# Contracting the norm-gate matmuls of a vision-transformer block over 128 partitions in place of 64

### What does this kernel compute?

```python
def _L0_attn_ref(x, Wq, Wk, Wv, Wo, q_scale, k_scale):
    q = jax.nn.silu(x @ Wq.T); k = jax.nn.silu(x @ Wk.T); v = jax.nn.silu(x @ Wv.T)
    ...  # 16 heads of 16 features
    r_q = jnp.linalg.norm(q, axis=-1, keepdims=True)
    r_k = jnp.linalg.norm(k, axis=-1, keepdims=True)
    q_dir = q / (r_q + EPS)
    k_dir = k / (r_k + EPS)
    scores = jnp.einsum('bhnd,bhmd->bhnm', q_dir, k_dir)
    scores = scores * (r_q * q_scale) * (swap(r_k) * k_scale)
    ...  # causal mask, softmax, probs @ v
    return out @ Wo.T

h = concatenate([cls_tok, patches(x) @ W + b])        # 64 images, 197 tokens, 256 features
h = h + _L0_attn_ref(_layernorm(h), ...)
h = h + _L0_ffn_ref(_layernorm(h), ...)               # relu squared, five spiking steps
```

### What does the change do?

`hcols` and `g_sb` grow from 64 to 128 partitions. The rows of `hcols` from 64 on are zero and come with the constant from memory; the rows of `g_sb` from 64 on are zeroed once at the start, through a block of zeros that VectorE fills and copies. The gate still writes the 64 rows that carry data. No instruction is added inside the loop, and the line of the g matmuls is the same: since it takes all partitions of both tiles, each now contracts over 128. The buffers of `P` and the table of positions are the same in both kernels.

```diff
-        hcols = sb("hcols", [4 * HEADS, 4, 2 * P], F32R)
+        hcols = sb("hcols", [P, 4, 2 * P], F32R)
...
-        g_sb = sb("g_sb", [4 * HEADS, QCOLS], F32R)
+        g_sb = sb("g_sb", [P, QCOLS], F32R)
...
-        hcolsf = th[0:4 * HEADS, :, 0:2 * P]
+        hcolsf = th[:, :, 0:2 * P]
+        zerosf = cn[:, 1, 0:QCOLS]
...
             dve.memset(p2[:, :, PCOLS:], 0.0)
+            dve.memset(zerosf, 0.0).then_inc(s_zero, 1)
...
             dve.tensor_copy(hcols[:, :, :], hcolsf)
+            dve.wait_ge(s_zero, 2)
+            dve.tensor_copy(g_sb[:, :], zerosf)
...
-                pool.tensor_tensor(g_sb[:, :], nwr, r2, ALU.mult).then_inc(s_rn, 1)
+                pool.tensor_tensor(g_sb[0:4 * HEADS, :], nwr, r2, ALU.mult).then_inc(s_rn, 1)
...
-    head_cols = np.zeros((4 * HEADS, 4, 2 * P), f)
+    head_cols = np.zeros((P, 4, 2 * P), f)
```

### Where does the old version spend its time?

One profiled execution on the slowest core, in us unless ns is written; L12 is line 12 of the kernel. 1 busy time (PEld: TensorE's weight loads), 2 busy tenths in 40 slices (PEclk: granted clock), 3 DMA queues, 4 the chain that ended last, 5 costly groups with the idle time before them and its releaser, 6 DMA issues.

```text
span 2167.8 us, 54998 instructions
## 1 busy us (share of the span) xinstructions
PE 2029.6 (94%) x18304; PEld 1553.3 (72%) x18304; DVE 1813.6 (84%) x7360; ACT 1456.3 (67%) x4001; POOL 1049.8 (48%) x2374
## 2 busy tenths in 40 slices
PE   4789999999999999999999999999999999999886
PEld 3567777777777777777777777777777777777664
DVE  4578888888888888888888888888888888888873
ACT  2367767677766767777666777766777666677651
POOL 1434554455455545545455554544554544555421
PEclk7679999999999999999999999999999999999998
DMA  3222221122222212222111222211222221121200
GB/s 131 79 58 69 77 77 54 42 69 68 76 77 60 60 47 66 76 77 77 54 54 58 66 77 76 77 54 38 69 71 76 77 57 52 58 66 54 54 10 15
DMA packets 74504, 138.34 MB, mean 64 GB/s; under 512 B 14576, under 2 KB 65392, under 8 KB 70000
## 3 DMA queue, kind: packets, MB, share of 16 engines
q1 hardware_dynamic: 74224, 134.82, 21.2%
HBM read 43.20 MB, written 12.91 MB: 26 GB/s over the span
## 4 chain that ended last, share of the span: by engine, by line
PE 78%; DVE 13%; ACT 4%; issue 3%; POOL 1%; DMA 0%; SPq 0%; ACTq 0%; DVEq 0%
PE bankD L622 15%; PE bankD L440 12%; PE bankD L595 5%; PE bankT L554 4%; PE bankD L610 4%; PE bankT L552 3%; PE bankS L531 3%; PE bankD L611 3%; PE bankD L612 3%; PE bankD L484 3%; DVE p L863 2%; PE bankD L485 2%; PE bankD L486 2%; DVE st L809 2%; PE bankT L550 2%
## 5 line engine op out<-in xcount | busy, mean ns | idle before, releaser
L745 ACT ACTIVATE p<-bankT 128x266 f16<-128x266 f32 x1024 | 394.7, 390 | 389.1 <-PE bankT L554 365.8
L863 DVE TENSOR_TENSOR p<-bankT,p 128x266 f16<-128x266 f32 x1024 | 417.3, 425 | 67.5 <-ACT bankT L748 64.1
L852 DVE CUSTOM_DVE_ANT_0 bankS<-bankS,rowmask 128x197 f32<-128x197 f32 x1024 | 409.2, 400 | 0.0
L748 ACT ACTIVATE bankT<-bankT 128x266 f32<-128x266 f32 x1024 | 390.1, 388 | 0.0
L622 PE MATMUL bankD<-hs,wproj 128*128 128x394 f32 x1024 | 373.7, 498 | 0.0
L1009 POOL TENSOR_TENSOR hs<-rr 128x394 f32<-128x394 f32 x256 | 213.6, 844 | 206.3 <-ACT rr L763 206.2
L848 DVE CUSTOM_DVE_ANT_0 bankS<-bankS,rowmask 69x69 f32<-69x69 f32 x1024 | 237.5, 232 | 90.1 <-PE bankS L531 78.5
L440 PE MATMUL bankD<-x_sb,wtok 128*128 128x392 f32 x768 | 289.6, 509 | 8.7 <-DMA btok<-b_tok 8.7
L554 PE MATMUL bankT<-keymask,eyeb 128*128 128x197 bf16 x1024 | 257.1, 252 | 0.0
L552 PE MATMUL bankT<-qst,kst 99*128 99x197 bf16 x1024 | 256.0, 251 | 0.0
L622 PEld LDWEIGHTS bankD<-hs,wproj 128*128 128x128 f32 x1024 | 180.3, 190 | 92.2
(11 more groups left out here) (130 smaller groups left out, 6322.6 us busy)
## 6 DMA issues: line engine op xcount, KB each, us to landing
qst<-part SPq DMA_DIRECT2D x192, 197.0 KB, 3.3
kst<-part SPq DMA_DIRECT2D x192, 197.0 KB, 2.9
x_sb<-x_t SPq DMA_DIRECT2D x32, 1176.0 KB, 5.4
out_t<-rr SPq DMA_DIRECT2D x32, 394.0 KB, 3.3
qst<-mp SPq DMA_DIRECT2D x192, 6.2 KB, 1.9
hs<-w_fc SPq DMA_DIRECT2D x1, 1024.0 KB, 10.0
wproj<-w_proj SPq DMA_DIRECT2D x1, 1024.0 KB, 11.8
wtok<-w_tok SPq DMA_DIRECT2D x1, 768.0 KB, 4.3
```

Of the source, the lines that this page charges most:

```text
L745: act.activation(p1[:, (SLOTS * p + n) % 3, 0:PCOLS], psum_of("st", n, p)[:, 0:PCOLS], ACT.Exp)
L748: act.activation(psum_of("st", n, p)[:, 0:PCOLS], psum_of("st", n, p)[:, 0:PCOLS], ACT.Exp).then_inc(s_p1, 1)
L852: dve.tensor_tensor_reduce(out=tail, in0=tail, in1=rowmask[:, TAIL:PCOLS], scale=1.0, scalar=2 * NEG, op0=ALU.add, op1=ALU.max, accum_out= ...
L863: dve.tensor_tensor(p2[:, (SLOTS * p + n) % 3, 0:PCOLS], psum_of("st", n, p)[:, 0:PCOLS], p1[:, (SLOTS * p + n) % 3, 0:PCOLS], ALU.subtrac ...
```

### How fast was the old version?

| What | Value |
|---|---|
| Time, median of 3 runs | 2160.96 us (2159.35 to 2167.76) |
| Profiled execution, its own time | 2169.69 us |
| Span of the profile | 2167.8 us |
| TensorE (PE) busy | 2029.6 us, 94% |
| VectorE (DVE) busy | 1813.6 us, 84% |
| ScalarE (ACT) busy | 1456.3 us, 67% |
| GpSimd (POOL) busy | 1049.8 us, 48% |
| g matmuls (L518) | 256 in the kernel, 8 for each pair |
| Chain that ended last | PE 78%, DVE 13%, ACT 4%, issue 3% |
| Mean granted TensorE clock | 0.966 of full speed |

### What was expected?

TensorE, busy 94% of the span, was taken to bound the kernel. Savings of 0.54 us a pair, 17 us over 32 pairs, were cut to 13 to 15 by waits; with about 1 us start-up added: 2147 us, range 2138 to 2157.

### Did it help?

The kernel needs nearly the same time, 0.41% less.

The changed kernel takes 2153.68 us (median of 8 runs, 2151.72 to 2155.0) against 2161.93 us before (median of 8, 2158.33 to 2167.76), a ratio of 0.9959 with a 95% interval of 0.9945 to 0.9973: 8.3 us or 0.4% faster. The forecast was 2147 us with a range of 2138 to 2157. The time lies in the range; the gain is 8 us where 14 were forecast, and it did not come from where the forecast put it. The forecast gave its larger chance, 0.64, to a gain of over 0.5%, and that did not come.

The account below looks back on a forecast made before the run.

Parts of the forecast that it names:

- Step one of the prediction: At the first four g matmuls of a pair: TensorE stops when operand height changes to 64 partitions and back, 0.35 us.
- Step two: g matmuls with 128 partitions: 198 columns each take about 0.09 us, scaled from 0.12 us for 256 columns.
- Step three: Per pair: 0.35 us from the first four g matmuls plus 0.19 from the last two, 0.54 us, 17 over 32 pairs.
- The allowance for the start: Start-up: a constant twice as large, a fill and a copy add about 1 us, a guess.
- The counter-case: g matmuls: height does not matter, stops belong to fp32r operands or semaphores, only start-up is left; about 2163 us.

### Why was the prediction right on the direction and the range, and wrong on the cause?

**The main cause.** The gain of 8.3 us (ratio 0.9959) is the granted clock of TensorE, not shorter work on the path. In the profiled executions, time at half clock added up over the whole span is 150 us before and 116 us after. What 33 us at half clock lose is half of it, 17 us; two periods of the changed kernel that were 1.0 us longer at full clock take 2 us back, and the two spans differ by 14.7 us. The profiled execution of the kernel before was its slowest. Over all timed executions the mean clock is 0.968 before (48) and 0.973 after (8), and 0.005 of 2160 us is 11 us, an estimate that the rounding of the clock makes uncertain by 1 or 2 us, for a measured gain of 8.3 us. The undisturbed period between pairs gives 1 us in all, from 63.36 to 63.33 us. Everything hangs on the height of the g matmuls: with all else of the change kept and 64 partitions in them, the kernel took 2163.29 us, a ratio of 0.9994 to before. With 96 partitions in place of 128 the ratio was 0.9959 again.

**It comes in two places, and not from every pair.** With 128 partitions in the first three pairs alone the ratio was 0.9982, with 128 in the other twenty-nine alone 0.9978, and their product is the whole; a gain spread evenly would have given 0.9996 and 0.9963. The first part is the filling of the pipeline: the clock is at half for 92 us of the first 200 before and for 79 us after. (The start varies: profiles of kernels with 64 partitions in the first three pairs have 82 to 99 us there, those with 96 or 128 have 79 to 82.) The second is a set of falls to 1.2 GHz in the steady stretch, each 1.6 to 1.8 us after the end of a wait of 0.85 us in which the g matmuls need a bank that ScalarE has yet to free. There are six in the profile before and none after, at about 1.8 us each (10.6 us in all).

**That the clock follows how much TensorE is given to do was tried from both sides.** With 64 partitions everywhere and four more g matmuls for each pair, put into that wait, the kernel took 2159.94 us, no fall was left in its profile, and the mean clock was 0.971, where the same kernel without the four has 0.968. With 128 partitions and half of the g matmuls left out it took 2159.46 us, a ratio of 0.9981 where the change has 0.9959, at a mean clock of 0.970 instead of 0.973. With more work the clock rose and with less it fell. The times moved the same way, but less surely: the ratio with the four matmuls more is 0.9988 and without them 0.9994, and those intervals overlap; those of 0.9981 and 0.9959 just touch. The Trainium skill, in "TensorE: Matmul & The Clock Gate", section "What's actually happening", says that "the default state is throttled, and activity releases the throttle". The clocks of these runs agree, 0.968 to 0.971 with work added and 0.973 to 0.970 with work left out.

**Step one of the prediction, that g matmuls of 64 partitions make TensorE stop on the way in and out: right.** The first one started 0.18 us after the score matmul ahead of it and starts 0.03 us after it with 96 or 128 partitions. On the way out the next matmul started 0.20 us after the last one of 64 partitions and starts 0.12 us after the last one of 96 or 128, where nothing else holds it. The Trainium skill's "TensorEngine Tiling (Array Packing)", section "Key Properties", has it that a change of tiling mode drains TensorE. By the trace's 0.18 and 0.03 us that agrees, with g the only matmuls of the kernel whose operands have 64 rows.

**Step two, that with 128 partitions each would hold TensorE for 0.09 us: too small.** Pairs of 128-partition g matmuls have starts 0.12 to 0.18 us apart (1046.75, 1046.92, 1047.05, 1047.22 for the four), while those of 64 were 0.11 us apart once the second of the block had started. I had taken 0.09 us from a stream of 256 columns scaled down to 198. The weight loads of the profile (186 ns median before, 190 ns after) did not become cheaper, and the last two g matmuls of a pair gained 0.09 us where 0.19 was forecast. The first four gained about 0.18 us where 0.35 was forecast, by an estimate: the 0.80 us from the score matmul ahead to the matmul behind, less 0.03 and 0.47 us for the four starts and 0.12 us for the way out.

**Step three, that the 0.54 us saved for a pair shorten the period: this is the step that failed.** The period is 63.33 us against 63.36, 1 us over the kernel in place of 17. The eight g matmuls of a pair stand in three blocks, of four, two and two, and the forecast counted only the middle one as lost in a wait. All three are: the matmul behind the first block now starts 0.25 us after VectorE has written its `p`, however few g matmuls stand ahead of it (0.27 before, when `p` was ready barely in time), and the one behind the last starts 0.05 us after VectorE's `q_hat` frees its bank (0.06 before). The whole saving of the first block but 0.01 us went into the wait for `p`. I had read neither, since a busy TensorE with no listed wait looks like a TensorE that sets the pace; its durations include the passage through the array and cover waits of 0.1 to 0.2 us. Leaving out half of the g matmuls left the usual period at 63.3 us, and the matmul behind the first block still 0.25 us after `p`. The right direction and a time inside the range came from the granted clock, which the forecast did not name: as to the cause, that was luck.

**The allowance for the start, 1 us, was if anything too large.** With the larger constant, the fill and the copy but 64 partitions, the ratio to before was 0.9994 with an interval of 0.9984 to 1.0004. In the trace the copy into `hcols` begins 0.2 us later (19.01 against 18.80 us), and what stands behind it 0.4 us later (19.79 against 19.40 us).

**The counter-case**, that the height does not matter and 2163 us result, did not come: 2163.29 us is what the kernel takes with the changed start-up and 64 partitions in the g matmuls.

**What stays open.** Around the wait the changed kernel does not issue more than before: 12 matmuls from the third group of g to the projection, in 2.95 us where it was 2.80, with a wait of 1.01 us where it was 0.85. Yet it keeps its clock. Whether the taller operands count for more or the missing stops do was not separated; 96 partitions did like 128. With the four matmuls added the clock rose although every stop was still there, so the stops alone do not bring it down. How the height shortens the time at half clock while the pipeline fills was not looked into either. Two of the changed kernel's periods are 1.0 us longer at full clock, and I did not follow why.

### What carries over to other kernels?

Before a saving on a busy TensorE is added up, look up what the next matmul waits for on the other engines: if it starts a fixed 0.05 to 0.3 us after an instruction of VectorE or ScalarE both before and after, the saving can be swallowed, as it was here, even where the profile lists no wait. When a small edit moves the time by some tenths of a per cent and the undisturbed period does not move, compare the granted clock of the two profiles, and of several executions, before any other explanation; matmuls that fill a wait can be free, as the 128 added here were.

### What did the runs show of the hardware that was not expected?

- Work put into a wait raised the granted clock: with 128 matmuls of 64 partitions more it was 0.971 where it had been 0.968, and the kernel took 2159.94 us against 2163.26 us before. Work left out lowered it, from 0.973 to 0.970: half of the g matmuls of 128 partitions gone, and 2159.46 us, where the ratio of the full set, 0.9959, would give 2154.4 us on that chip.
- The kernel before spread over 2158.7 to 2169.4 us in 48 executions, and the clock went with it: the four executions at 0.971 took 2158.7 to 2159.1 us, the six at 0.965 and 0.966 took 2164.1 to 2169.4 us.
- g matmuls of 64 partitions followed each other faster inside their block (0.11 us, behind the second) than those of 128 (0.12 to 0.18 us).
